# A routed-expert transformer layer on one core: first blocks of the experts taken from their own columns

## The diff under test

The first 4 of the 20 tiles take the first block of each of the 16 experts, in the experts' order, whatever the token counts are. Their matmuls read the weights in place, from the experts' own columns, and their list entries are constants. The plan then covers the other 64 blocks in 16 tiles, which copy to `w_now` as before; VectorE and ScalarE copy tile 4's weights ahead of the other tiles' work. An expert has room for 33 blocks in its lists in place of 32. The plan moves from expert 12's columns to shared scratch, the blocks are counted by rounding instead of by comparison with a list of edges, and the tiles in the columns of experts 9 to 15 are put in another order, with `xn`, `xT` and `squares` in shared scratch. Experts 10 to 15 are issued in another order and at other points.

```diff
@@ sizes @@
-SPLIT = SLOTS // BT
-NLISTS = NE * SPLIT
+NFIXED = NE // NB
+SPLIT = SLOTS // BT + 1
+NLISTS = NE * SPLIT
+NPLAN = NTILE - NFIXED
@@ arena: the columns of experts 9 to 15, which hold tiles of the attention part first @@
-        xn = [arena(D) for _ in range(2)]
-        xT_pair = arena(4 * P)
-        xT = [xT_pair[:, u * 2 * P:(u + 1) * 2 * P] for u in range(2)]
-        squares = [arena(2 * HEADS * (HD + 1)).rearrange("p (h d) -> p h d", d=HD + 1) for _ in range(2)]
+        terms_2 = arena(8 * D).rearrange("p (k u d) -> p k u d", k=4, u=2)
+        words = [arena(2 * D).rearrange("p (u d) -> p u d", u=2) for _ in range(2)]
+        terms_3 = arena(8 * D).rearrange("p (k u d) -> p k u d", k=4, u=2)
+        arena(4 * D)
         qk_pad = [arena(2 * HEADS * HPAD) for _ in range(2)]
+        arena(WCOL - 4 * HEADS * HPAD)
         turned = arena(4 * CHUNKS * P)
         kT, qT = ([turned[:, (2 * k + u) * CHUNKS * P:(2 * k + u + 1) * CHUNKS * P] for u in range(2)] for k in range(2))
         terms_0 = turned[:, 0:8 * D].rearrange("p (k u d) -> p k u d", k=4, u=2)
-        words = [arena(2 * D).rearrange("p (u d) -> p u d", u=2) for _ in range(2)]
-        terms_2, terms_3 = (arena(8 * D).rearrange("p (k u d) -> p k u d", k=4, u=2) for _ in range(2))
-        arena(WCOL_SPARE - 20 * D - 2 * 2 * HEADS)
-
+        arena(WCOL - 4 * CHUNKS * P)
+
+        h_all = arena(NSEQ * D)
         v_pair = arena(2 * HEADS * HPAD)
         v_aug = [v_pair[:, u * HEADS * HPAD:(u + 1) * HEADS * HPAD] for u in range(2)]
-        h_all = arena(NSEQ * D)
...
+        xn = [share_a(D) for _ in range(2)]
+        xT_pair = share_a(4 * P)
+        xT = [xT_pair[:, u * 2 * P:(u + 1) * 2 * P] for u in range(2)]
+        squares = [share_a(2 * HEADS * (HD + 1)).rearrange("p (h d) -> p h d", d=HD + 1) for _ in range(2)]
...
-        plan_room = carver(weights, 12 * WCOL, 13 * WCOL)
+        plan_room = carver(shared, 2 * HEADS * HPAD, WCOL)
@@ block.sync: loads @@
                 if i == 3:
-                    load_expert(13)
+                    load_expert(11)
+                if i == 4:
+                    load_expert(10)
+            load_expert(14)
+            for u in range(2):
+                sp.wait_ge(sem(f"p_kT{u}"), NPAIR)
+                sp.wait_ge(sem(f"p_qT{u}"), NPAIR)
+            load_expert(12)
             store_and_load(NPAIR - 2, [])
-
-            sp.wait_ge(sem("p_sT0"), NPAIR)
-            sp.wait_ge(sem("p_sT1"), NPAIR)
-            for e in (10, 11):
-                load_expert(e)
-
-            sp.wait_ge(sem("p_logit0"), NPAIR)
-            sp.wait_ge(sem("p_logit1"), NPAIR)
-            sp.wait_ge(sem("rows0"), 16)
-            sp.wait_ge(sem("plan"), N_PLAN)
-            load_expert(12)
-            sp.wait_ge(sem("rows1"), 16)
-            load_expert(NE - 2)
-            load_expert(NE - 1)
+            for u in range(2):
+                sp.wait_ge(sem(f"p_sT{u}"), NPAIR)
+            load_expert(13)
+            for u in range(2):
+                sp.wait_ge(sem(f"p_logit{u}"), NPAIR)
+            load_expert(15)
@@ block.gpsimd @@
-            nc.gpsimd.iota(list_edge[:, :], [[BT, SPLIT]], base=BT, channel_multiplier=0,
+            nc.gpsimd.iota(blk_first[:, :], [[NB * SPLIT, NFIXED]], base=0, channel_multiplier=NLISTS,
...
             def list_tile(q):
 
-                pool.wait_ge(sem("blk_entry"), 1)
+                if q >= NFIXED:
+                    pool.wait_ge(sem("blk_entry"), 1)
                 G.indirect_dma_start(
                     out=blk_token[:, q:q + 1], out_offset=None, in_=lists,
                     in_offset=bass.IndirectOffsetOnAxis(ap=blk_entry[:, q:q + 1], axis=0),
@@ block.scalar @@
             def take_last(q, part):
 
                 lo, hi = ((0, WI_COLS), (WI_COLS, WCOL))[part]
-                freed(act, sem(("b_hid", "b_y")[part]), q)
-                for e in range(max(NB * q, ARENA_FIRST), min(NB * q + NB, NE)):
-                    act.wait_ge(sem(f"weights{e}"), 80)
+                if q > NFIXED:
+                    act.wait_ge(sem(("b_hid", "b_y")[part]), q)
+                else:
+                    act.wait_ge(sem("weights"), 80 * ARENA_FIRST)
+                    for e in range(ARENA_FIRST, NE):
+                        act.wait_ge(sem(f"weights{e}"), 80)
                 S.copy(w_now[NB - 1][:, lo:hi], weights[:, bass.ds(last_at[q % 2] + lo, hi - lo)]).then_inc(
                     sem(("wi_last", "wo_last")[part]), 1)
 
             def last_column(q):
-                return act.value_load(blk_col[(NB - 1) * BT:(NB - 1) * BT + 1, q:q + 1], min_val=0, max_val=(NE - 1) * WCOL)
-
-            act.wait_ge(sem("blk_col"), 1)
-            act.wait_ge(sem("weights"), 80 * ARENA_FIRST)
-            last_at = [last_column(0), None]
-            take_last(0, 0)
-            take_last(0, 1)
+                return act.value_load(blk_col[(NB - 1) * BT:(NB - 1) * BT + 1, q - NFIXED:q - NFIXED + 1], min_val=0, max_val=(NE - 1) * WCOL)
+
+            last_at = [None, None]
             turn_rows(0)
             relu(0)
             for q in range(NTILE):
                 if q + 1 < NTILE:
-                    last_at[(q + 1) % 2] = last_column(q + 1)
-                    take_last(q + 1, 0)
+                    if q + 1 > NFIXED:
+                        last_at[(q + 1) % 2] = last_column(q + 1)
+                        take_last(q + 1, 0)
                     turn_rows(q + 1)
                 turn_hid(q)
-                if q >= 1:
+                if q > NFIXED:
                     take_last(q, 1)
                 if q + 1 < NTILE:
                     relu(q + 1)
+                if q == NFIXED - 2:
+                    act.wait_ge(sem("blk_col"), 1)
+                    last_at[NFIXED % 2] = last_column(NFIXED)
+                    take_last(NFIXED, 0)
+                if q == NFIXED - 1:
+                    take_last(NFIXED, 1)
@@ block.vector: plan @@
+                rank_step(V.tensor_scalar(split, at, -0.5 - BT / 2, ROUND_BT, ALU.add, ALU.add))
+                rank_step(V.tensor_scalar(split, split, -ROUND_BT, 1.0 / BT - NLISTS, ALU.add, ALU.mult))
...
-                V.scalar_tensor_tensor(slots[:, first:first + count], split, 1.0 - BT * NLISTS, at, ALU.mult, ALU.add).then_inc(sem("slots"), 1)
+                V.tensor_tensor(slots[:, first:first + count], split, at, ALU.add).then_inc(sem("slots"), 1)
...
-            big, big2 = (plan_room(NTILE * NE).rearrange("p (j e) -> p j e", e=NE) for k in range(2))
-            nb, cum, spare = (cols(plan, a, NE) for a in (16, 32, 48))
-            nth, ej, within, length, late = (cols(plan, 112 + 32 * a, NTILE) for a in range(5))
-            over_k = plan_room(NE * SPLIT).rearrange("p (e k) -> p e k", k=SPLIT)
+            dve.wait_ge(sem("halves"), 10)
...
-            planned(V.scalar_tensor_tensor(over_k, total[:, :].unsqueeze(2).broadcast_to([P, NE, SPLIT]), BT + 0.5,
-                                           list_edge[:, :].unsqueeze(1).broadcast_to([P, NE, SPLIT]), ALU.add, ALU.is_gt))
-            planned(V.tensor_reduce(nb, over_k, AX, ALU.add))
-            planned(V.tensor_tensor_scan(cum, plan_ones[:, :], nb, 0.0, ALU.mult, ALU.add))
-            planned(V.tensor_scalar(spare, nb, -1.0, float(SPLIT), ALU.mult, ALU.add))
+                return v.unsqueeze(1).broadcast_to([P, NPLAN, NE])
+
+
+            planned(V.tensor_scalar(more, total[:, :], 0.5 - BT / 2, ROUND_BT, ALU.add, ALU.add))
+            planned(V.tensor_scalar(more, more, -ROUND_BT, 1.0 / BT, ALU.add, ALU.mult))
+            planned(V.tensor_tensor_scan(cum, plan_ones[:, :], more, 0.0, ALU.mult, ALU.add))
+            V.tensor_scalar(spare, more, -1.0, float(SPLIT), ALU.mult, ALU.add).then_inc(sem("spare"), 1)
             planned(V.tensor_scalar(nth, blk_idx[:, :], 1.0, cum[:, NE - 1:NE], ALU.add, ALU.min))
-            planned(V.tensor_tensor(big, over(cum), nth.unsqueeze(2).broadcast_to([P, NTILE, NE]), ALU.is_lt))
+            planned(V.tensor_tensor(big, over(cum), nth.unsqueeze(2).broadcast_to([P, NPLAN, NE]), ALU.is_lt))
+            dve.wait_ge(sem("spare"), 1)
             planned(V.tensor_tensor(big2, big, over(spare), ALU.mult))
             planned(V.tensor_reduce(length, big2, AX, ALU.add))
-            V.scalar_tensor_tensor(blk_entry[:, :], length, list_step[:, 0:1], nth, ALU.add, ALU.add).then_inc(sem("blk_entry"), 1)
+            V.scalar_tensor_tensor(blk_entry[:, NFIXED:NTILE], length, list_step[:, 0:1], nth, ALU.add, ALU.add).then_inc(sem("blk_entry"), 1)
             planned(V.tensor_reduce(ej, big, AX, ALU.add))
             V.tensor_scalar(blk_col[:, :], ej, float(WCOL), None, ALU.mult).then_inc(sem("blk_col"), 1)
+            planned(V.tensor_tensor(by_block, total[:, :].rearrange("p (q k) -> p q k", k=NB),
+                                    of_block[:, :].unsqueeze(1).broadcast_to([P, NFIXED, NB]), ALU.mult))
+            planned(V.tensor_reduce(counts, by_block, AX, ALU.add))
```

(134 more changed lines are left out.)

5 lines of the change are left out of this document (removed).

## What the kernel has to compute

```python
B, S, D, F, E = (8, 512, 192, 768, 16)   # sizes in use: B, S = 16, 128
CAP = 64
normed = (x * jax.lax.rsqrt(var + EPS)).astype(x.dtype) * ln_w
logits = jnp.einsum('bsd,de->bse', normed, w_router)
probs = jax.nn.softmax(logits, axis=-1)
onehot = jax.nn.one_hot(jnp.argmax(probs, axis=-1), E)
priority = jnp.cumsum(onehot, axis=1)
keep = onehot * (priority <= CAP)
dispatch = keep[..., None] * jax.nn.one_hot((priority - 1.0).astype(jnp.int32), CAP)
expert_in = jnp.einsum('bsec,bsd->becd', dispatch, normed)
h = jax.nn.relu(jnp.einsum('becd,edf->becf', expert_in, wi))
expert_out = jnp.einsum('becf,efd->becd', h, wo)
combined = jnp.einsum('bsec,becd->bsd', dispatch, expert_out)
routed = jnp.sum(dispatch, axis=(2, 3)) > 0
next_states = jnp.where(routed[..., None], combined, normed)
return x + router_prob * next_states
```

## Where the time went without the edit

| | before |
|---|---|
| median of 3 runs | 361.23 us (358.48 to 364.18) |
| the profiled execution's own time | 358.48 us |
| its span in the profile | 356.7 us |
| TensorE matmul busy | 306.9 us (86%) |
| VectorE busy | 272.5 us (76%) |
| ScalarE busy | 194.8 us (55%) |
| GpSimd busy | 182.5 us (51%) |
| copies to `w_now` on VectorE (L1219) | 120, 84.8 us busy, 762 ns each |
| copies to `w_now` on ScalarE (L748) | 40, 46.0 us busy, 1153 ns each |

### Profiler output for the unedited kernel

How to read it: one execution, slowest core, us unless ns; L and a number is a source line. 1 busy time by engine, 2 the same in 40 slices (tenths; PEclk the granted TensorE clock), 3 DMA queues, 4 the chain that set the end, 5 groups by cost and what they waited for, 6 DMA issues and landing times.

```text
span 356.7 us, 10052 instructions
## 1 busy us (share of the span) xinstructions
PE 306.9 (86%) x3798; PEld 196.5 (55%) x3798; DVE 272.5 (76%) x758; ACT 194.8 (55%) x328; POOL 182.5 (51%) x179
## 2 busy tenths in 40 slices
PE   8966999899899999699999753693999999999960
PEld 3413567667677777477877531242455555555540
DVE  7667798868989897996776766862788888888940
ACT  3613475527576666357565421263577777777730
POOL 5777662788586850037101074613356657766421
PEclk9565799969999999999999995998799999999996
DMA  4445941225739690472515292296112122122100
GB/s 92 105 98 143 283 131 35 63 52 104 187 42 275 143 231 5 132 200 68 137 64 138 71 260 70 61 274 186 36 35 62 46 57 69 43 54 69 46 11 0
DMA packets 34496, 37.26 MB, mean 104 GB/s; under 512 B 5783, under 2 KB 32189, under 8 KB 34446
## 3 DMA queue, kind: packets, MB, share of 16 engines
q1 hardware_dynamic: 25680, 24.20, 24.0%
q0 software_dynamic: 8192, 11.84, 15.3%
q10 hardware_dynamic: 576, 0.59, 0.5%
HBM read 30.18 MB, written 6.82 MB: 104 GB/s over the span
## 4 chain that ended last, share of the span: by engine, by line
PE 61%; DVE 18%; issue 6%; DMA 4%; ACT 2%; SPq 2%; POOL 2%; DVEq 2%; POOLq 0%; ACTq 0%
PE psum L1545 11%; PE psum L1276 8%; PE psum L1523 7%; PE psum L1277 7%; PE psum L1333 5%; PE psum L1528 4%; PE psum L1347 3%; PE psum L1535 3%; PE psum L1414 3%; DMA weights<-in_wo 2%; POOL weights L406 2%; PE psum L1373 2%; DVE small L876 2%; DMA weights<-pair_rows,ids 2%; PE psum L1270 1%
## 5 line engine op out<-in xcount | busy, mean ns | idle before, releaser
L1219 DVE COPY shared<-weights 128x1152 f32 x120 | 84.8, 762 | 26.3 <-issue 12.4
L748 ACT COPY shared<-weights 128x1152 f32 x40 | 46.0, 1153 | 15.0 <-DVE blk_col L1210 9.0
L537 POOL DMA_INDIRECT tower_out<-shared,oidx x20 | 26.5, 1325 | 47.2 <-DVE shared L1233 44.0
L1545 PE MATMUL psum<-shared 128*32 128x192 f32 x960 | 43.5, 330 | 2.2 <-DVE shared L1233 2.1
L1545 PEld LDWEIGHTS psum<-shared 128*32 128x32 f32 x960 | 29.8, 110 | 21.1 <-issue 14.9
L1523 PE MATMUL psum<-shared 128*32 128x384 f32 x320 | 31.2, 510 | 7.1 <-DVE shared L1219 6.6
L1276 PE MATMUL psum<-shared,weights 96*128 96x192 f32 (+1 forms) x96 | 33.8, 435 | 0.0
L957 DVE TENSOR_REDUCE guard<-psum 128x12 bf16<-128x1536 f32 x16 | 28.1, 1755 | 4.1 <-PE psum L1333 4.1
L1277 PE MATMUL psum<-shared,weights 97*128 97x192 f32 (+1 forms) x96 | 30.8, 403 | 0.0
L445 POOL TENSOR_TENSOR small<-small,mhalf 128x2 f32<-128x2 f32 x16 | 13.1, 821 | 30.6 <-DVE small L884 30.4
L464 POOL TENSOR_TENSOR small<-small,mhalf 128x4 f32<-128x4 f32 x8 | 8.7, 1086 | 35.5 <-DVE small L996 35.5
(11 more groups left out here) (199 smaller groups left out, 673.7 us busy)
## 6 DMA issues: line engine op xcount, KB each, us to landing
weights<-in_wo SPq DMA_DIRECT2D x16, 576.0 KB, 6.9
weights<-in_wi SPq DMA_DIRECT2D x32, 192.0 KB, 4.6
weights<-in_wi SPq DMA_DIRECT2D x32, 96.0 KB, 4.9
token_rows<-shared SPq DMA_DIRECT2D x14, 192.5 KB, 2.9
tower_out<-shared SPq DMA_DIRECT2D x14, 96.0 KB, 2.9
token_rows<-shared ACTq DMA_DIRECT2D x2, 192.5 KB, 3.1
blk_token<-expert_lists,blk_entry POOLq DMA_INDIRECT x20, 2.5
shared<-token_rows,blk_token POOLq DMA_INDIRECT x20, 3.2
```

What stands on the lines that cost most here:

```text
L537: G.indirect_dma_start(out=out, out_offset=bass.IndirectOffsetOnAxis(ap=oidx[q % 2][:, :], axis=0), in_=res[q % 2], in_offset=None, bounds ...
L748: S.copy(w_now[NB - 1][:, lo:hi], weights[:, bass.ds(last_at[q % 2] + lo, hi - lo)]).then_inc(sem(("wi_last", "wo_last")[part]), 1)
L1219: V.tensor_copy(w_now[k][:, lo:hi], weights[:, bass.ds(at[q % 3][k] + lo, hi - lo)]).then_inc(sem(("wi_now", "wo_now")[part]), 1)
L1545: last = T.matmul(psum[q % 2][k * BT:(k + 1) * BT, 3, 0:D], hidT[:, c * P + k * BT:c * P + (k + 1) * BT], w_now[k][:, WI_COLS + c * D:WI_C ...
```

## Timing with the edit

Faster: a run takes 2.2% less time than it did.

The kernel now takes 352.30 us (median of 12 runs, 347.88 to 357.62), against 360.01 us for the kernel before, run beside it. The ratio is 0.978, with a 95% interval of 0.973 to 0.984: the kernel is faster, but whether by more than 2% the runs leave open. The profiled execution took 352.31 us with a span of 350.6 us, 6.1 us less than the span before.

What follows compares the result with a forecast made beforehand. The prediction took TensorE to bound the expert stage once it runs, except for tile 3's wait for weights. Tile 4 coming 8.9 us earlier gave 361.2 - 8.9 = 352.3 us; it predicted 352 us, range 347 to 357.

Steps and rivals of the forecast that it cites:

- TensorE paces the tiles at 5.35 us: Expert stage: TensorE bounds it once it runs, first matmuls of tiles 1 and 2 being 5.35 us apart without a wait.
- tile 3 is the exception: Expert stage before the change: tile 3 waits 5.90 us for the last experts' weights, then first matmuls take 2.79 us, not 1.50.
- tile 1's wait of 0.70 us: Start of the expert stage: tile 1 loses its 0.70 us wait for a VectorE weight copy.
- The step that was mis-sized: Start of the expert stage: tile 0's first matmul stays at 228.20 us, set by the list and row gathers.
- its strongest way to the other side: Before tile 0: extra loads slow list scatters and row gathers about 5 us; gain 4 us, about 357 us; within 2%, chance 0.27.
- the other sixteen tiles keep their pace: Expert stage after the first four tiles: the sixteen tiles copy their weights as before and keep their pace.
- 8.9 us were forecast for tiles 0 to 4: Expert stage: tile 1 at about 232.3 us plus three 5.35 us periods puts tile 4 at 248.4 us, against 257.33 before.

## Looking back

### Why the prediction was right, and where it was not

**The main cause.** The kernel gained 7.7 us (360.01 to 352.30) because the weights of the last experts land before tile 3 needs them. With the wait for them and the low clock behind it, the first matmuls of tiles 0 and 4 lay 29.13 us apart; they lie 20.11 us apart now. The runs show that the order of the loads does it. With the loads alone moved ahead, and every copy kept, the kernel took 350.68 us, a ratio of 0.973 (0.964 to 0.981). With the loads of experts 12, 14 and 15 put back and everything else of the change kept, it took 361.88 us, a ratio of 1.000 (0.995 to 1.006). Both kernels keep the new placement of the attention tiles, and in both the plan lies outside expert 12's columns, so that alone does not bring the gain. The loss came in part by another way than before: tile 3 waited only 2.02 us, and the rest was lost because VectorE's copies for tile 4, written ahead of the first result, stood waiting for the late weights.

**What bounds the stage.** The prediction said that TensorE paces the tiles at 5.35 us and that tile 3 is the exception: 5.90 us of waiting, and then matmuls at the lower clock. This held. Tile 3 now follows tile 2 by 5.35 us, and the granted clock from 250 to 260 us is 1.00 where it was 0.77. Of the 9.02 us, 5.97 lie between the starts of tiles 2 and 3 (11.32 us before, 5.35 now; 5.90 of it was the wait), 2.28 in the slow tile behind it (7.62 us to tile 4, now 5.34), and 0.77 between tiles 0 and 1 (4.84 and 4.07). The last piece of the weights had landed at 247.28 us (239.34 + 7.94) and tile 3 began at 249.71, so that 2.43 of the 5.90 us were VectorE's part behind the landing: it fetched the column numbers and copied.

**The copies.** The prediction gave the in-place reading only tile 1's wait of 0.70 us, and this held: counted from tile 0, tile 1 comes 0.70 us later in the kernel with the loads alone, and tile 4 0.77 us. Some of it is lost again behind tile 4: from tile 0 to tile 19 the difference is 0.46 us (101.34 against 100.88; 109.40 before). The intervals of the two kernels' ratios overlap, so their times do not tell them apart. The copies that the change takes away, 24 of 0.77 us on VectorE and 8 of 1.15 us on ScalarE, lay beside a busy TensorE and bought no more than that.

**The step that was mis-sized.** The prediction said that tile 0's start stays at 228.20 us; it came at 230.55. Two things lie in these 2.35 us. The first is attention, which ended 1.81 us later (212.53 against 210.72 us) and is no fixed cost of the change: in a second trace of the same kernel it ended at 210.18 us. The second is 0.54 us between the end of attention and tile 0 (0.14 us in the second trace). The load of expert 15 is now in flight when the last list scatter runs, and that scatter takes 2.7 to 3.3 us in the three traces with that load beside it, against 2.2 us in the three without. In the first trace of the change it took 0.91 us more, and the steps before and behind it 0.37 us less. The prediction had named this contention as its strongest way to the other side, at 5 us, a figure that it worked out from no row; the scatter lost 0.5 to 1.1 us. The Trainium skill, "DMA: Bandwidth & Descriptors", section "Issuing engines are not separate DMA queues", says that transfers started from different engines run on the same 16 DMA engines and interleave. The longer scatter from GpSimd (3.11 against 2.18 us) beside a load from SP fits this; the interleaving itself no run here shows.

**The pace behind.** The prediction said that the other sixteen tiles keep their pace. From tile 4 to tile 19 it was 80.77 us against 80.27, nearly so. Of the 0.50 us, 0.30 lie at tile 5, which starts 5.65 us behind tile 4 instead of 5.35. ScalarE copies its block of tile 4 not ahead of all tiles, as VectorE does, but between its work for tiles 2 to 5; two copies back to back from 253.78 us (2.20 us) came just before its copy of tile 5's transposed rows, for which TensorE waited 0.23 us.

**The sum.** 8.9 us were forecast for tiles 0 to 4 and 9.02 measured: this term was right, and the runs show its cause. That the time of 352 us met the measured 352.30 so closely is in part luck. The forecast started from 361.2 us, where the twelve runs of the kernel before that ran beside the change have their median at 360.01; and of the 8.9 us only 7.7 show between those medians, 1.2 less. The two differences cancel. A second set of runs of the same change has 350.11 us against 360.62, or 10.5 us.

### What to carry to other kernels

When a bound engine has one long wait in an otherwise even stage, price that wait and the slower clock behind it first, and ask which transfer ends it and what holds that transfer back; here it was the plan's scratch in the columns that the load of expert 12 needed, and the loads of experts 14 and 15 stood behind that one in SP's program. The Trainium skill, "DMA: Bandwidth & Descriptors", section "Rules for kernel authors", says to issue a DMA early and to wait for it late. These runs agree: 350.68 us with the early issue alone, 361.88 us with the rest of the change and three loads issued late. Then look at what stands behind a wait in an engine's program: with the copies of tile 4 written ahead of the first result, late loads held VectorE idle for 24.76 us and with it the results, the scatters and the next gathers.

### What the runs showed of the hardware

The load of one expert (1,152 KB of weights), in flight beside a list scatter, stretched the scatter from 2.2 us, the time in three traces without it, to between 2.7 and 3.3 us in three traces with it.

The stretch of low clock in the attention part is not the same in every execution of the same program. Windows of the change in its first trace (columns: stretch, busy time of PE, PEld, DVE, ACT and POOL, granted clock, DMA share, GB/s):

```profile
76.00:80.00 4.00, 2.32 (x8) 1.06 (x6) 2.17 (x5) 1.74 (x4) 3.80 (x4) 1.00 0.35 49
80.00:84.00 4.00, 4.00 (x64) 3.28 (x65) 3.58 (x16) 3.32 (x8) 3.36 (x3) 0.63 0.42 53
84.00:88.00 4.00, 4.00 (x35) 3.12 (x34) 1.56 (x6) 0.98 (x4) 3.11 (x3) 0.51 0.69 135
```

The same windows of the same kernel in its second trace:

```profile
76.00:80.00 4.00, 4.00 (x8) 2.35 (x9) 2.44 (x8) 1.48 (x3) 3.75 (x4) 0.50 0.23 39
80.00:84.00 4.00, 4.00 (x68) 2.96 (x67) 2.66 (x12) 2.57 (x7) 3.13 (x3) 0.92 0.40 53
84.00:88.00 4.00, 3.77 (x49) 3.02 (x50) 3.75 (x12) 3.65 (x9) 3.39 (x3) 1.00 0.63 134
```

In the first the clock stayed full until 80 us and fell after TensorE had been busy for only 2.32 of 4 us; in the second it was already at the lower level, half of full speed, from 76 to 80 us. The stretch from the third to the sixth exponential of attention took 35.2 and 33.7 us in these two, and 33.7 to 39.2 us over the six traces. What moves it from one execution to the next stays open; no run here was made for it.
